# Second expert layer on float32 activations and weights instead of split half-precision halves

### Which function is being tuned?

```python
router_probs = softmax(x @ Wr + br)          # 8 experts
top_probs, top_idx = max and argmax of router_probs
h = gelu(einsum('bsd,edh->bseh', x, W1) + b1, approximate=False)   # 128 -> 512
expert_out = einsum('bseh,ehd->bsed', h, W2) + b2                  # 512 -> 128
x = x + 0.5 * expert_out[chosen] * top_probs
```

### What was edited?

The table of W2 holds float32 values, scaled as before, in the bytes of the two halves; the low halves of W2 are no longer made. The split of the activations goes. The projection reads `act` and the float32 weights, in four matmuls a tile, and waits for the Gelu. The Gelu waits for the projection that frees its buffer. The two ring slots that VectorE fills are filled by two instructions, one for each layer's part.

```diff
@@ sync
-            sp.wait_ge(low_dve, 5)
+            sp.wait_ge(low_dve, 1)
+            sp.wait_ge(w2_high, 4)
@@ scalar, gelu
                 if later(f, i) or s >= RING:
-                    sc.wait_ge(actl_ready, n + (1 - RING))
+                    sc.wait_ge(y_ready, n + (1 - RING))
@@ scalar, start
-                nc.scalar.activation(table[:, QE[h], 2 * HIDDEN:3 * HIDDEN], w2f[:, QE[h], :], ACT.Copy,
+                nc.scalar.activation(rows32[:, QE[h], HIDDEN:2 * HIDDEN], w2f[:, QE[h], :], ACT.Copy,
                                      scale=WSCALE).then_inc(w2_high, 1)
@@ vector
-            def act_split(f, i, s):
-                n, r = f * NT + i * TURN + s, s % RING
-                v.wait_ge(gelu_ready, n + 1)
-                if later(f, i) or s >= RING:
-                    v.wait_ge(y_ready, n + (1 - RING))
-                nc.vector.tensor_copy(acth[:, r, :], act[:, r, :]).then_inc(acth_ready, 1)
-                v.wait_ge(acth_ready, n + 1)
-                nc.vector.tensor_tensor(actl[:, r, :], act[:, r, :], acth[:, r, :], ALU.subtract).then_inc(actl_ready, 1)
@@ vector, copy_weights
-                nc.vector.tensor_copy(ringW[:, s, :], table[:, bass.ds(e, 1), :]).then_inc(w_copied, 1)
+                nc.vector.tensor_copy(ringW[:, s, 0:2 * HIDDEN], table[:, bass.ds(e, 1), 0:2 * HIDDEN])
+                nc.vector.tensor_copy(ring32[:, s, HIDDEN:2 * HIDDEN], rows32[:, bass.ds(e, 1), HIDDEN:2 * HIDDEN]).then_inc(w_copied, 1)
@@ vector, start
-            for h in range(4):
-                low_halves(w2f, 2 * HIDDEN, w2_high, h, QE[h])
+            v.wait_ge(w2_high, 4)
@@ tensor, project
-                pe.wait_ge(actl_ready, n + 1)
+                pe.wait_ge(gelu_ready, n + 1)
...
-                o, w = bank[3 + s % 2][:, 0:D], ringW[:, s, 2 * HIDDEN:]
+                o, w = bank[3 + s % 2][:, 0:D], ring32[:, s, HIDDEN:2 * HIDDEN]
...
                 for c in range(HC):
-                    hi, lo = w[:, c * P:(c + 1) * P], w[:, HIDDEN + c * P:HIDDEN + (c + 1) * P]
-                    ah, al = acth[:, r, c * P:(c + 1) * P], actl[:, r, c * P:(c + 1) * P]
-                    nc.tensor.matmul(o, ah, hi, start=False, stop=False)
-                    nc.tensor.matmul(o, ah, lo, start=False, stop=False)
-                    last = nc.tensor.matmul(o, al, hi, start=False, stop=(c == HC - 1))
+                    last = nc.tensor.matmul(o, act[:, r, c * P:(c + 1) * P], w[:, c * P:(c + 1) * P], start=False, stop=(c == HC - 1))
```

More of the change, by code:

```diff
@@ L144, in program @@
         act = sb("act", [P, RING, HIDDEN])
-        acth, actl = sb("acth", [P, RING, HIDDEN], F16), sb("actl", [P, RING, HIDDEN], F16)
         ybuf = sb("ybuf", [P, TURN, D])
@@ L189, in program @@
         hid_ready, gelu_ready = sem("hid_ready"), sem("gelu_ready")
-        acth_ready, actl_ready = sem("acth_ready"), sem("actl_ready")
         y_ready, y_copied = sem("y_ready"), sem("y_copied")
@@ L689, in experts @@
                     copies(f, 0, s)
-                    act_split(f, 0, s)
                     if s == 1 and f == 1:
@@ L702, in experts @@
                         copies(f, i, s)
-                        act_split(f, i, s)
                 for s in range(TURN):
                     copies(f, TURNS - 1, s, last=True)
-                    act_split(f, TURNS - 1, s)
                     if f == 0 and s == 0:
```

### What does the profiler show before the change?

The page is one execution under the profiler, slowest core; times in us unless marked ns, Lnnn a source line. Parts: engine busy times, 40 slices in busy tenths (PEclk is TensorE's granted clock), DMA queues, the critical chain, the costliest instruction groups (busy, mean ns, idle before and its releaser), DMA issues. The chain is left out here.

```text
span 267.9 us, 6208 instructions
## 1 busy us (share of the span) xinstructions
PE 181.5 (68%) x2080; PEld 156.6 (58%) x2080; DVE 192.6 (72%) x506; ACT 126.3 (47%) x286; POOL 81.4 (30%) x79
## 2 busy tenths in 40 slices
PE   0251711999999948980796689643896989999100
PEld 0251510899999946750684488522796979999100
DVE  0978983578777795786869697875799676877431
ACT  2893601765666675652423241212844556666300
POOL 3014887500017200371021030660005600650271
PEclk9999999999999999998598866985899899999755
DMA  6999255588889901110000000416166659893152
GB/s 183 344 329 337 89 198 192 179 284 283 274 294 305 307 9 32 47 41 20 0 4 1 0 0 2 186 49 225 32 207 219 229 187 306 294 313 127 55 152 59
DMA packets 38330, 42.80 MB, mean 160 GB/s; under 512 B 3116, under 2 KB 30884, under 8 KB 38308
## 3 DMA queue, kind: packets, MB, share of 16 engines
q1 hardware_dynamic: 28112, 34.34, 37.4%
q0 software_dynamic: 2048, 4.20, 5.8%
q10 hardware_dynamic: 8148, 3.99, 5.3%
HBM read 12.51 MB, written 9.04 MB: 80 GB/s over the span
## 5 line engine op out<-in xcount | busy, mean ns | idle before, releaser
L343 POOL DMA_INDIRECT yback<-sorted_y,pos x32 | 32.5, 1017 | 86.3 <-DMA sorted_y<-ybuf 77.7
L333 POOL DMA_INDIRECT sorted_x<-xs,pos x32 | 36.6, 1143 | 44.3 <-issue 44.3
L408 ACT ACTIVATE act<-bank 128x512 f32<-128x512 f32 x60 | 35.8, 598 | 23.5 <-PE bank L935 14.6
L933 PE MATMUL bank<-ringT,ring 128*128 128x128 f16 x240 | 45.9, 227 | 0.0
L934 PE MATMUL bank<-ringT,ring 128*128 128x128 f16 x240 | 45.9, 227 | 0.0
L935 PE MATMUL bank<-ringT,ring 128*128 128x128 f16 x240 | 45.8, 227 | 0.0
L951 PE MATMUL bank<-ring,actl 128*128 128x128 f16 x240 | 43.9, 221 | 0.0
L949 PE MATMUL bank<-ring,acth 128*128 128x128 f16 x240 | 43.9, 221 | 0.0
L950 PE MATMUL bank<-ring,acth 128*128 128x128 f16 x240 | 43.8, 221 | 0.0
L666 DVE TENSOR_TENSOR actl<-act,acth 128x512 f16<-128x512 f32 x60 | 41.8, 696 | 2.1
L401 ACT COPY ringT<-bank 128x256 f16<-128x256 f16 x60 | 22.3, 371 | 41.1 <-PE bank L911 40.9
(11 more groups left out here) (118 smaller groups left out, 378.9 us busy)
## 6 DMA issues: line engine op xcount, KB each, us to landing
ring<-rows SPq DMA_DIRECT2D x40, 512.0 KB, 3.4
ringX<-sorted_x SPq DMA_DIRECT2D x20, 192.0 KB
sorted_y<-ybuf ACTq DMA_DIRECT2D x20, 192.0 KB, 2.8
w1f<-w_in SPq DMA_DIRECT2D x2, 1024.0 KB, 9.0
w2f<-w_in SPq DMA_DIRECT2D x4, 512.0 KB, 7.1
sorted_x<-zeros SPq DMA_DIRECT2D x2, 960.0 KB, 10.2
x<-x_in SPq DMA_DIRECT2D x2, 512.0 KB, 4.4
out<-x SPq DMA_DIRECT2D x8, 128.0 KB, 2.0
```

Source lines behind the costliest of these rows:

```text
L333: nc.gpsimd.indirect_dma_start(out=sorted_x, out_offset=bass.IndirectOffsetOnAxis(ap=pos[g][:, t:t + 1], axis=0), in_=xs[g][:, t, :], in_o ...
L343: nc.gpsimd.indirect_dma_start(out=yback[g][:, t, :], out_offset=None, in_=sorted_y[0:(g + 1) * GTILES * P, :], in_offset=bass.IndirectOff ...
L408: nc.scalar.activation(act[:, s % RING, :], bank[s % RING][:], ACT.Gelu, scale=1.0 / WSCALE).then_inc(gelu_ready, 1)
L933: nc.tensor.matmul(o, hi, xh, start=False, stop=False, skip_group_check=True)
```

### How long did it take before?

| | us |
|---|---|
| median of 3 runs (lowest, highest) | 269.2 (268.42, 269.62) |
| profiled execution: its own time | 269.75 |
| profiled execution: span | 267.9 |
| busy: TensorE, VectorE, ScalarE, GpSimd | 181.5, 192.6, 126.3, 81.4 |
| from 64 to 80 us (in expert stage 1), busy: TensorE, VectorE, ScalarE | 16.00, 12.25, 10.48 |
| VectorE, `acth` and `actl`, 60 each: busy | 25.8 and 41.8 |
| first to last projection matmul of stage 1 | 50.5 to 107.3 |
| stage 2: first turn of a tile | 183.94 |
| stage 2: TensorE idle at 219.35 (L911), for the rows of tile 15 | 0.96 |
| stage 1: TensorE idle at 103.64 (L880), for the copy `xnT` | 0.73 |
| granted TensorE clock, 60 to 115 and 215 to 250 | 1.00 |

### What did the forecast say?

The prediction took TensorE to set the pace in the two expert stages of 30 tiles each. Its sum: 269.2 + 16.8 (matmuls) - 8.8 (waits) - 3.0 (start) = 274.2 us, range 269.5 to 279.

### Faster or slower?

Slower: a run takes 3.1% more time than it did.

The changed kernel takes 278.05 us (median of 4 runs, 275.99 to 278.06) against 268.81 us for the kernel before: 9.2 us more, a ratio of 1.0312 with a 95% interval of 1.0281 to 1.0343.

The account below looks back on a forecast made before the run.

Parts of the forecast that it names:

- The matmuls cost 0.28 us more a tile, 16.8 us in all, all on the path: Both expert stages, TensorE: four float32 matmuls (0.93 us) replace twelve half-precision ones (0.67), +16.8 us for 60 tiles.
- The other reading, by the 512-column ones: Rival, expert stages: float32 streams by column rate, only 0.19 us more a tile, 11.4 in all; chance of faster 0.09.
- the faster scatters that were to bring it near 267: Rival's addition, second expert stage: its scatters run faster too, so the kernel ends near 267 us; no separate size.
- VectorE's 67 us of splitting leave the loop, but they were hidden there: Expert loop, VectorE: 67 us of splitting activations goes, but was hidden apart from the waits counted separately.
- 8.8 us of waits come back: Expert stages, TensorE: 7.1 us in six split waits, 0.96 for tile 15, 0.73 for transposed rows are given back.
- The start gives 3.0 us: Kernel start: VectorE drops 4.62 us of low halves, four slow GpSimd scatters quicken, first tile released about 3 us earlier.
- The mechanism: Start: while VectorE writes low halves, GpSimd's scatters, which release the first tile, take 1.96 us each against 0.96 later.
- Attention only shifts: Attention stages between the expert stages: they only shift in time; no term in the sum.
- the largest term: Both expert stages, TensorE: the dearer float32 matmuls, +0.28 us a tile, 16.8 us for 60 tiles.

### Why was the prediction right and where it was too small?

The main cause of the 9.2 us is the price of the float32 matmuls on TensorE, the engine that sets the pace of both expert stages. Four of them take 0.95 us a tile where twelve in half precision took 0.67; a tile takes 2.00 us in place of 1.723, and there are 60. With the twelve products put back alone the kernel took 265.97 us instead of 278.05.

- *The matmuls cost 0.28 us more a tile, 16.8 us in all, all on the path.* Right: 0.277 and 16.6. It was read from other float32 matmuls of the same 128x128 shape (0.116 to 0.124 us a record, measured 0.119). The other reading, by the 512-column ones (0.107 us for 128 columns), was the way to "no change" (its sum with the other terms gives 268.8 us; the faster scatters that were to bring it near 267 had no price), and it was wrong: with the moving columns halved a record still cost 0.112 us, so at this size the rate per column is not what counts.
- *VectorE's 67 us of splitting leave the loop, but they were hidden there.* Right: with the split put back a tile still takes 2.00 us, and the kernel took 278.84 us.
- *8.8 us of waits come back.* This step failed, at the end of the first expert stage. The prediction counted each wait there as time won: 1.13, 2.23 and 0.30 us for the split and 0.73 for the transposed rows, 4.4 us in all. Of these 0.8 us came back (tile 24 to the last projection: 14.3 us before, 14.8 after, and five slower tiles add 1.4). It was taken that nothing else would end last. But ScalarE's chain for the next layer norm (two table loads of 1.28 us, root, Gelu, norm, copy) was about as long. With the other waits gone it left one gap of 2.47 us, and behind that gap TensorE ran at half clock (0.50 from 108 to 111 us). With the root and norm one step earlier in ScalarE's program that gap went, the clock stayed at 1.00, tile 24 to the last projection took 12.5 us, and the kernel took 275.80 us. In two other runs, which only put VectorE passes back at the start and leave ScalarE's chain in its old place, the gap stood (2.48 and 2.47 us) but the clock stayed at 1.00, and the same stretch took 13.4 us. So the chain accounts for 0.9 us of the shortfall of 3.6 and the clock for about 1.4, which not every execution pays; the remaining 1.2 us have no run of their own. The second stage gave back more than forecast: 2.2 us longer, where its tiles add 8.3, since beside the waits (0.84, 2.17, 0.43 us, and 0.96 for tile 15's rows, 4.4 in all) a stretch at half clock behind the 2.17 us went too. The prediction had no term for the clock, and that this stretch helped it was luck.
- *The start gives 3.0 us.* Mis-sized: the first tile is turned 2.1 us earlier and the first projection starts 1.1 us earlier. Four scatters had been slow before (2.08, 1.96, 1.96 and 1.56 us), and two stay slow: one of 2.23 us beside the low halves of W1, which the change keeps, and one of 1.67 beside the split of the token rows, which moved forward. And TensorE's half-precision matmuls came at the slow spacing of 0.107 us until 49.5 to 49.8 us in both kernels, whether it started the hidden layer at 46.8 or at 44.7. That moment varies from run to run: with only the norm moved, the start being that of the changed kernel, they were fast from 47.3 us and the first projection stood at 48.60 instead of 49.84. So the size of 1.1 us holds for the one profiled execution. The mechanism was right but for a condition: four such VectorE passes with a wait between them left the scatters at 0.96 us, the same four without a wait made them 1.96.
- *Attention only shifts.* Right, to 0.2 us.

So the forecast of 274.2 us had the way and the largest term right, and it expected 11.8 us back where the span shows 8.3 (16.6 less 8.3): about 3.6 too few at the end of the first stage and 1.9 at the start, 1.7 more than forecast in the second stage. The measured 278.05 lies inside 269.5 to 279, near its upper end.

### What carries over to other kernels?

Where TensorE sets the pace, price a change of type by the spacing of records of the same shape in the same trace, not by the count of matmuls or by the rate per column of wider ones: one float32 matmul of 128x128x128 (0.238 us) cost more than four half-precision ones (0.22), and did the work of three. Before counting a removed wait as a gain, ask what the second engine in line is doing at that moment: the list of waits names only the last. And a gap of some microseconds on TensorE can cost twice, once in itself and once in the clock behind it. But the second part comes and goes: the same gap of 2.5 us cost 1.4 us of clock in one trace and nothing in two others, so look at the granted clock in each trace before a small difference is given a cause.

### What did the runs show of the hardware?

- A record of a float32 matmul costs nearly the same for 8, 64 and 128 moving columns: 0.110, 0.112 and 0.119 us. All three have the same 128x128 weight load; that this load sets the price is inferred.
- GpSimd's indirect DMAs beside VectorE passes with two inputs in SBUF took 1.96 us, beside the same passes with a semaphore wait between them, and one output place for all four, 0.96. The Trainium skill, "SBUF — State Buffer", section "SBUF: two separate sides", describes the port pair that the two engines share as an exclusive lock held for a whole instruction, which a VectorE instruction with two SBUF inputs takes only against a GpSimd one that reads SBUF. That the scatters double fits it, as they read their positions there; that a wait between passes seems enough to let them through is what these two runs add.
- The length of a gap on TensorE does not say whether the granted clock falls behind it. It fell to 0.50 behind gaps of 2.17 us (the kernel before, at 205 us), 2.47 (the changed kernel), 2.52 (half the moving columns) and 1.90 (products put back). It stayed at 1.00 behind gaps of 2.23 us (the kernel before, at 99 us), 2.48 and 2.47 (the changed kernel with passes put back at the start), 2.75 (products put back, at 100 us), and 1.49, 1.66 and 1.70 in other runs.
- At the start of stage 1 of the changed kernel half-precision matmuls come 0.107 us apart (45.13, 45.23, 45.34), while the record of the granted clock says 1.00. It is the spacing that the same matmuls have at 192.15, 192.25 and 192.36 us, where the record says 0.50. Timeline rows and the stretch:

```profile
45.13 0.31 PE L920 MATMUL bank<-ringT,ring 128*128 128x128 f16 x1
45.23 0.31 PE L921 MATMUL bank<-ringT,ring 128*128 128x128 f16 x1
45.34 0.31 PE L922 MATMUL bank<-ringT,ring 128*128 128x128 f16 x1
```

```profile
46.00:47.00 1.00, 1.00 (x9) 0.72 (x8) 0.00 (x0) 0.97 (x2) 0.71 (x1) 1.00 0.82 200
```

So the clock of a stretch is better read from the matmuls' own spacing where the two differ.
